# A spectral and windowed convolution block on eight cores: six edits to column fills, squares, low halves and output

## The chip, the cores and the metric

The program runs on all 8 cores of one Trainium2 chip, each core working on its own 2 of the 16 images; the cores share no data. The metric is the device time of one execution in microseconds (us), that of the slowest core. In each core TensorE (PE) multiplies and writes to PSUM, which has 8 banks of 128 x 512 fp32; VectorE (DVE), ScalarE (ACT) and GpSimd (POOL) compute; SyncE (SP) issues most of the transfers. Weight loads of TensorE are listed as PEld.

## The reference

For every image x (32 channels, 128 x 128, fp32), with gn a normalization of each channel over its pixels:

```python
x = x + spectral(gn(x))   # rfft2, a 32x32 channel mix of the 2 x 32 x 32 lowest frequencies, irfft2
x = x + window(gn(x))

def window(x):
    q  = conv3x3_depthwise(conv1x1(x, q_w))
    kv = conv7x7_depthwise(conv1x1(x, kv_w));  k, v = split(kv)
    out = unpatchify(ifft2(fft2(patches8x8(q)) * fft2(patches8x8(k))).real)
    mu = out.mean(channels); var = ((out - mu) ** 2).mean(channels)
    out = (out - mu) / sqrt(var + 1e-5) * ln_w + ln_b
    return conv1x1(out * v, proj_w) + proj_b
```

## The kernel before

One hand-written program per core with one list of instructions per engine. The order on each engine is the order of the calls in the source, and semaphores (`wait_ge`, `then_inc`) tie the engines together. No scheduler moves anything.

**First residual.** Stage 1 transforms both images (`pe_stage1`), the channel mix multiplies by 16 MB of weights (`pe_mix`), and the result goes out to HBM and comes back turned, as tile `Y`. Then, per image, `pe_rows` (L697, matmuls at L709) makes the inverse row transform, ScalarE copies it (`act_rows`, L1067, at L1072), and `pe_cols` (L713, matmuls at L724) makes eight fills of a PSUM bank, each of which VectorE adds to the image (L1357) and ScalarE squares for the statistics (L1082). `COL_BANK` (L78) names the banks that the fills of an image take in turn: 2 banks for image 0 and 3 for image 1.

**Filter tables T.** Between and behind these stands `pe_taps` (L964, matmuls at L981): 16 fills (`T_FILLS`) that turn filter taps into frequency tables. Fill f needs the copy of fill f-4, by ScalarE (L1233) or VectorE (L1539). Fills 0 to 3 stand ahead of the rows, 4 to 7 behind image 0's columns, 8 to 15 behind the first four column fills of image 1.

**Split into halves.** The normalized image is written as fp16 high half `xh` (ScalarE, `act_xh`, L1085) and low half `xl` = x - xh (VectorE, `dve_xl`, L1396), in the pieces that `x_split` (L413) lists: four column ranges, of which the third is 10 of the 17 tiles of 8 columns wide. `sp_xs` (L467) sends them to `xs` in 13 transfers, and SP then issues the load of the 2 MB table `toep_v` (L581). Then `pe_pw` (L735, matmuls at L755) makes the 1x1 convolutions in 28 bank fills for each half of the channels, evacuated by ScalarE (L1116) and VectorE (L1413). Column fills 4 to 7 of image 1 are inserted there.

**Body of an image** (`pe_body` L867, `act_body` L1137, `dve_body` L1480). Filters and products run unit by unit (L765, L826). Then the channel statistics: VectorE sums, TensorE folds (L893), VectorE subtracts the mean in four passes of 128 x 1024 (L1504, semaphore `cen`), ScalarE squares in eight steps of 128 x 512 into the two tiles `tmp` in turn (L1168, semaphore `sq_made`), TensorE sums each step (`pe_var`, L830, matmuls at L835, semaphore `sq_used`), and ScalarE takes the root. Step k waits for the sum of step k-2, which frees its tile. Behind that VectorE inverts the root (L1511) and normalizes, scales and gates in one unbroken list of passes; in image 0's body the low halves of image 1 (`dve_xl(1)`) stand ahead of the inversion. TensorE makes the v filters meanwhile (L765), then `pe_warm` (L916, matmuls at L919) issues idle-time matmuls whose result nobody reads; their number is `WARM["turn"]` (L116). Last, `pe_turn` (L848) and `pe_project` (L861) alternate eight times, VectorE adds each result (L1445), and SP sends out a quarter of the image after every second one, as 4 transfers of 32 partitions (L514).

Of the kernel before, what the change touches and what calls it, by code (L numbers as in the profile page):

```python
# [32 lines left out]
NCORES = 8  # L33
# [44 lines left out]
COL_BANK = ((6, 0), (4, 5, 6))  # L78
# [152 lines left out]
def build(nc, x, x_by_row, mix_w, w1x1, taps_qk, toep_v, small_w,  # L231
# [5 lines left out]
    with ctx:  # L237
# [100 lines left out]
        tmp = [sb(ctx, f"tmp{i}", [P, BANK]) for i in range(2)]  # L338
# [43 lines left out]
        xh_made = sem("xh_made"); xl_made = sem("xl_made"); x1c_made = sem("x1c_made"); normal = sem("normal")  # L382
# [30 lines left out]
        def x_split(t, i):  # L413
# [6 lines left out]
                     for a, z in ((1, h), (h, PB))] +  # L420
# [46 lines left out]
        def sp_xs(sp, b, d):  # L467
# [16 lines left out]
            sp.wait_ge(xl_made, b + d + 1)  # L484
            sp.wait_ge(pads_zero, n + 2)
# [6 lines left out]
        def sp_body(sp, b, last):  # L492
# [17 lines left out]
            for q in range(OUT_PARTS):  # L510
                sp.wait_ge(pj_added, b * 8 + 8 // OUT_PARTS * (q + 1))
                part = slice(PIX // OUT_PARTS * q, PIX // OUT_PARTS * (q + 1))
                for hl in range(HL):
                    sp.dma_start(out[b].rearrange("c (l r) w -> l c (r w)", l=HL)[hl][:, part],  # L514
                                 x1[b][hl * C:(hl + 1) * C, part]).then_inc(out_done, 16)
            if last:
                sp.wait_ge(out_done, (b + 1) * OUT_PARTS * 64)
# [82 lines left out]

        def pool_residual(pool, n):
# [13 lines left out]
        def _(pool):  # L615
# [26 lines left out]
            pool_pads(pool, 2)  # L642
            pool_residual(pool, 2)
# [69 lines left out]
        def pe_cols(i, f):  # L713
# [6 lines left out]
            if f >= n:  # L720
                pe.wait_ge(x1_added, 8 * i + f - n + 1)
            for r in range(2):
# [144 lines left out]
        def pe_body(b, last_image):  # L867
# [29 lines left out]
            for k in range(8):  # L897
# [89 lines left out]
        def _(pe):  # L987
# [149 lines left out]
        def act_body(act, b, last_image):  # L1137
# [23 lines left out]
            for k in range(8):  # L1161
                act.wait_ge(cen, b * 4 + k // 2 + 1)
                if k >= 2:
                    act.wait_ge(sq_used, b * 8 + k - 1)
                else:
                    if due(b * 8):
                        act.wait_ge(pj_filled, b * 8)
                nc.scalar.activation(by_half(tmp[k % 2][:, :]),  # L1168
# [483 lines left out]
```

## Time and profile before

| what | value |
|---|---|
| median of 3 runs | 343.33 us (343.05 to 358.64) |
| profiled execution, its own time | 343.91 us |
| span of its slowest core (core 5) | 342.1 us |
| spans of the eight cores | 330.0 to 342.1 us |
| TensorE busy / VectorE / ScalarE / GpSimd | 84% / 49% / 52% / 6% of the span |
| granted TensorE clock, mean of core 5 | 0.949 of full |

The span runs from the first to the last instruction of a core, and the profiled execution's own time has 1.8 us around it. The rows of core 5 are the ones to read for the time of the program, unless another core is named. A share of busy time averages stages that wait for different things, so each edit has to be read in its own stage. The granted clock of a stretch lies between 1.00 (2.4 GHz) and 0.50 (1.2 GHz).

### The profile page before, as it was taken

The page shows a single profiled execution, that of the slowest core. Times are in us where ns is not written, and L with a number is a line of the kernel's source. Part 1 is how long each engine was busy: PE and PEld are TensorE (multiplying, and loading weights), DVE is VectorE, ACT ScalarE, POOL GpSimd, SP SyncE. Part 2 cuts the span into 40 slices and gives each one's busy share as a digit, 9 for nine tenths or more (in the row PEclk, how much of TensorE's full clock was granted, in tenths as well). Part 3 has the DMA queues.
Part 4 walks back from the last instruction along what each step waited for, and adds up shares of the span by engine and source line. Part 5 has one row for each costly group of instructions (what it writes and reads, how often), then busy time and mean ns, then how long its engine had stood idle before and what let it go on. Part 6 is the DMA issues. An engine that isn't in the chain of part 4 may idle for free.

```text
span 342.1 us, 8869 instructions; the slowest of 8 cores (330.0 to 342.1 us)
## 1 busy us (share of the span) xinstructions
PE 288.3 (84%) x3858; PEld 206.9 (60%) x3858; DVE 167.1 (49%) x293; ACT 176.9 (52%) x329; POOL 21.2 (6%) x37
## 2 busy tenths in 40 slices
PE   0989869675639868999999988989999999979794
PEld 0957647454637858865577634667865586535573
DVE  1946413212006657725357279925803383557633
ACT  1457545121225938646686754724856694354421
POOL 4000001113000140000000000000040000000000
PEclk9999989989678989989999999989999999999989
DMA  6999998996899289714540461925155422200026
GB/s 160 276 361 327 332 333 300 335 251 167 277 241 296 65 171 193 255 28 118 127 105 6 119 132 33 187 49 148 35 138 126 115 58 64 62 2 0 2 76 170
DMA packets 28310, 53.38 MB, mean 156 GB/s; under 512 B 4072, under 2 KB 18536, under 8 KB 25192
## 3 DMA queue, kind: packets, MB, share of 16 engines
q1 hardware_dynamic: 27440, 52.26, 56.5%
q8 instruction: 30, 0.49, 0.6%
q10 hardware_dynamic: 576, 0.30, 0.4%
q0 software_dynamic: 256, 0.26, 0.3%
q14 instruction: 8, 0.07, 0.1%
HBM read 32.49 MB, written 5.24 MB: 110 GB/s over the span
## 4 chain that ended last, share of the span: by engine, by line
PE 64%; DMA 13%; ACT 10%; DVE 5%; issue 3%; SPq 2%; POOL 0%; ACTq 0%; DVEq 0%; POOLq 0%
PE bank L765 26%; DMA Wm<-in_mix_w 8%; PE bank L755 7%; PE bank L861 6%; PE bank L724 6%; PE bank L668 4%; PE bank L826 4%; PE bank L848 3%; PE bank L681 2%; ACT xk L1116 2%; PE bank L709 2%; PE bank L835 2%; DMA xt<-in_x_by_row 2%; ACT tmp L1168 1%; DMA spectra<-ys 1%
## 5 line engine op out<-in xcount | busy, mean ns | idle before, releaser
L765 PE MATMUL bank<-xk,T 128*64 128x256 f32 x768 | 96.0, 403 | 1.7 <-ACT xk L1116 1.1
L765 PEld LDWEIGHTS bank<-xk,T 128*64 128x64 f32 x768 | 57.9, 138 | 40.3 <-issue 10.0
L1152 ACT ACTIVATE qks<-bank 64x512 f32<-64x512 f32 x64 | 37.9, 592 | 31.5 <-PE bank L765 31.1
L1421 DVE TENSOR_TENSOR qks<-qks 128x512 f32<-128x512 f32 x32 | 20.5, 688 | 42.8 <-DMA qks<-qks 42.7
L755 PE MATMUL bank<-w,xs 96*128 96x48 f16 x1088 | 33.4, 183 | 3.0 <-ACT xk L1116 1.1
L755 PEld LDWEIGHTS bank<-w,xs 96*128 96x128 f16 x1088 | 30.8, 96 | 7.5 <-issue 2.9
L1413 DVE COPY xk<-bank 128x480 f32<-128x480 f32 (+1 forms) x52 | 30.1, 623 | 10.6 <-PE bank L755 10.4
L1116 ACT ACTIVATE xk<-bank 128x480 f32<-128x480 f32 x60 | 32.0, 573 | 3.7 <-PE bank L755 3.0
L1357 DVE SCALAR_TENSOR_TENSOR x<-bank,x 128x512 f32<-128x512 f32 x16 | 11.1, 692 | 28.6 <-PE bank L724 28.4
L939 PE MATMUL bank<-Wm,bd 128*32 128x128 f32 x512 | 17.9, 287 | 7.8 <-issue 4.7
L668 PE MATMUL bank<-fh_sb,xt 128*128 128x128 f32 x128 | 17.7, 306 | 8.0 <-DMA xt<-in_x_by_row 7.8
L668 PEld LDWEIGHTS bank<-fh_sb,xt 128*128 128x128 f32 x128 | 17.2, 221 | 8.1 <-issue 8.1
L1445 DVE TENSOR_TENSOR x<-bank,x 128x256 f32<-128x256 f32 x32 | 12.1, 420 | 20.5 <-PE bank L861 20.4
L939 PEld LDWEIGHTS bank<-Wm,bd 128*32 128x32 f32 x512 | 14.8, 116 | 11.7 <-issue 7.9
L709 PE MATMUL bank<-tables_sb,Y 128*32 128x64 f32 x512 | 12.9, 269 | 10.3 <-DMA Y<-spectra 6.3
L1181 ACT ACTIVATE tmp<-bank 128x512 f32<-128x512 f32 x16 | 9.4, 598 | 22.2 <-PE bank L848 22.2
L861 PE MATMUL bank<-tmp,small_w_sb 64*128 64x256 f32 x128 | 20.1, 441 | 0.5 <-ACT tmp L1181 0.5
L1347 DVE TENSOR_TENSOR ys<-ys,bank 128x256 f32<-128x256 f32 x16 | 6.0, 418 | 26.9 <-PE bank L960 26.9
L709 PEld LDWEIGHTS bank<-tables_sb,Y 128*32 128x32 f32 x512 | 12.4, 193 | 10.6 <-issue 10.6
L826 PE MATMUL bank<-qks,tables_sb 128*64 128x512 f32 x64 | 16.6, 592 | 0.0
L1222 ACT COPY by_im<-bank 128x256 f32<-128x256 f32 x16 | 5.2, 375 | 22.0 <-PE bank L939 22.0
L1133 ACT ACTIVATE o_sb<-o_sb,small_w_sb 128x256 f32<-128x256 f32 x24 | 12.2, 589 | 8.3 <-DVE o_sb L1478 8.3
(106 smaller groups left out, 359.3 us busy)
## 6 DMA issues: line engine op xcount, KB each, us to landing
Wm<-in_mix_w SPq DMA_DIRECT2D x16, 1024.0 KB, 27.4
xt<-in_x_by_row SPq DMA_DIRECT2D x8, 512.0 KB, 12.4
x<-in_x SPq DMA_DIRECT2D x4, 1024.0 KB, 15.7
qks<-qks SPq DMA_DIRECT2D x64, 64.0 KB, 2.0
qks<-qks SPq DMA_DIRECT2D x32, 128.0 KB, 2.3
out_y<-x SPq DMA_DIRECT2D x32, 128.0 KB, 2.2
xs<-xh SPq DMA_DIRECT2D x12, 272.0 KB, 6.0
basis<-in_basis SPq DMA_DIRECT2D x4, 784.0 KB
```

Source lines behind the costliest of these rows:

```text
L668: last = nc.tensor.matmul(bank[f % 4][:, c * P:(c + 1) * P], xt[i][:, 4 * f + c, :], fh_sb[:, :], start=True, stop=True)
L709: last = nc.tensor.matmul(bank[ROW_BANK[f]][32 * s:32 * s + 32, o * 64:(o + 1) * 64], Y[:, :, 8 * f + o], eh_sb[:, s * 64:(s + 1) * 64], s ...
L724: last = nc.tensor.matmul(bank[COL_BANK[i][f % n]][:, r * 256:(r + 1) * 256], (rows_sb, rows_early)[i][q // 8][:, q % 8].rearrange("p l o ...
L755: last = nc.tensor.matmul(bank[PW_BANK[r % 4]][:, k * GC:(k + 1) * GC], xs[:, p, PS * rb:PS * rb + WR, :].rearrange("k r c -> k (r c)"), w ...
L765: last = nc.tensor.matmul(bank[to][64 * e:64 * e + 64, i * NP:(i + 1) * NP], T[:, g * GC + ch, t, :], xk[:, ch, :, t:t + PB].rearrange("p ...
L826: last = nc.tensor.matmul(bank[6 + u % 2][64 * e:64 * e + 64, :], inv_sb[:, PP * e:PP * e + PP], KS[e][u % RING], start=True, stop=True)
L861: last = nc.tensor.matmul(bank[PJ_BANK[jc % 2][s]][:, 0:NP], projw_sb[half, e * P:(e + 1) * P], tmp[jc % 2][half, :].rearrange("p (j e n) ...
L939: last = nc.tensor.matmul(mix_bank(n, half, qp)[32 * g:32 * g + 2 * MIX, at * 4 * C:(at + 1) * 4 * C], bd[n % 2][:, K8 * g + K8 // 2 * hal ...
L1116: nc.scalar.activation(o, i, ACT.Copy).then_inc(pw_act, 1)
L1152: last = nc.scalar.activation(dst[e][u % RING][64 * e:64 * e + 64], bank[4 + ty][64 * e:64 * e + 64, :], ACT.Copy)
L1413: nc.vector.tensor_copy(o, i).then_inc(pw_dve, 1)
L1421: last = nc.vector.tensor_tensor(KS[e][u % RING], QQ[e][u % RING], KS[e][u % RING], ALU.mult)
```

## The change

Six edits go in together.

- **Columns of image 0** take three banks in turn: `COL_BANK[0]` becomes (6, 0, 7). The third fill waits for VectorE's copy of table fill 3, which was in bank 7.
- **T fills 8, 9 and 10** move ahead of image 1's first four column fills on TensorE.
- **Squares** are made in four steps of 128 x 1024 instead of eight of 128 x 512. The steps take turns in `both_tmp` (the two old tiles as one) and in two free banks' worth of `qks`.
- **Low halves.** `x_split` has five pieces: the wide third one is cut at tile 12 (`XL_SPLIT`). In image 1, GpSimd makes the last two pieces (`pool_xl`), a quarter of the low half, after `mu_filled`; SP waits for both engines.
- **Warm matmuls** ahead of the turn: 16 instead of 10, each of them two instructions.
- **Output** leaves as the tile lies in SBUF, one transfer of 128 partitions for each quarter, and the host puts the pixels in order.

```diff
-COL_BANK = ((6, 0), (4, 5, 6))
+COL_BANK = ((6, 0, 7), (4, 5, 6))
-XH_SPLIT = 6
+XH_SPLIT, XL_SPLIT = 6, 12
-WARM = {"mix": 8, "last_quarter": 5, "spectra": 4, "late_spectra": 4, "turn": 10}
+WARM = {"mix": 8, "last_quarter": 5, "spectra": 4, "late_spectra": 4, "turn": 16}
...
-        tmp = [sb(ctx, f"tmp{i}", [P, BANK]) for i in range(2)]
+        both_tmp = sb(ctx, "both_tmp", [P, 2 * BANK])
+        tmp = [both_tmp[:, i * BANK:(i + 1) * BANK] for i in range(2)]
+        deviation = [both_tmp[:, :], qks[:, 5:7].rearrange("p a n -> p (a n)")]
...
-                     for a, z in ((1, h), (h, PB))] +
+                     for a, z in ((1, h), (h, XL_SPLIT), (XL_SPLIT, PB))] +
...
             sp.wait_ge(xl_made, b + d + 1)
+            if b + d > 0:
+                sp.wait_ge(xl_made_pool, b + d)
...
-                for hl in range(HL):
-                    sp.dma_start(out[b].rearrange("c (l r) w -> l c (r w)", l=HL)[hl][:, part],
-                                 x1[b][hl * C:(hl + 1) * C, part]).then_inc(out_done, 16)
+                sp.dma_start(out[b][:, part], x1[b][:, part]).then_inc(out_done, 16)
...
+        def pool_xl(pool, i):
+            pool.wait_ge(mu_filled, i)
+            pool.wait_ge(normal, 2 * i + 2)
+            pool.wait_ge(xh_made, 2 * i + 2)
+            for (dst, src), (hi, _) in list(zip(x_split(xl, i), x_split(xh, i)))[3:]:
+                last = nc.gpsimd.tensor_tensor(dst, src, hi, ALU.subtract)
+            last.then_inc(xl_made_pool, 1)
...
             if f >= n:
                 pe.wait_ge(x1_added, 8 * i + f - n + 1)
+            elif COL_BANK[i][f] == T_BANK[3]:
+                pe.wait_ge(t_dve, T_DVE.index(3) + 1)
...
-            pe.wait_ge(sq_made, b * 8 + k + 1)
-            for e in range(2):
-                last = nc.tensor.matmul(bank[7][64 * e:64 * e + 64, 0:NP], pair_sb[:, :],
-                                        tmp[k % 2][:, e * NP:(e + 1) * NP], start=(k == 0), stop=(k == 7))
+            pe.wait_ge(sq_made, b * 4 + k + 1)
+            for h in range(2):
+                for e in range(2):
+                    at = h * BANK + e * NP
+                    last = nc.tensor.matmul(bank[7][64 * e:64 * e + 64, 0:NP], pair_sb[:, :],
+                                            deviation[k % 2][:, at:at + NP], start=(k + h == 0), stop=(k + h == 4))
...
             pe_rows(1)
+            pe_taps(range(LATE_T, LATE_T + 3))
             for f in range(4):
                 pe_cols(1, f)
-            pe_taps(range(LATE_T, T_FILLS))
+            pe_taps(range(LATE_T + 3, T_FILLS))
...
-            for k in range(8):
-                act.wait_ge(cen, b * 4 + k // 2 + 1)
+            for k in range(4):
+                act.wait_ge(cen, b * 4 + k + 1)
                 if k >= 2:
-                    act.wait_ge(sq_used, b * 8 + k - 1)
+                    act.wait_ge(sq_used, b * 4 + k - 1)
...
-            for k, ((dst, src), (hi, _)) in enumerate(zip(x_split(xl, i), x_split(xh, i))):
+            pieces = list(zip(x_split(xl, i), x_split(xh, i)))
+            for k, ((dst, src), (hi, _)) in enumerate(pieces[:3] if i > 0 else pieces):
```

TensorE behind the row transform of image 1, before (L709 rows, L724 columns, L981 table fills 8 to 10):

```order
L709 MATMUL bank<-tables_sb,Y 32x64 x127
L724 MATMUL bank<-tables_sb,o_sb 128x256 [waits bt_made]
L724 MATMUL bank<-tables_sb,o_sb 128x256 x5
L724 MATMUL bank<-tables_sb,o_sb 128x256 [waits x1_added]
L724 MATMUL bank<-tables_sb,o_sb 128x256
L981 MATMUL bank<-tq,basis 128x64 [waits t_act,basis_in2]
L981 MATMUL bank<-tq,basis 128x64 x15
```

The same place in the change (L722 rows, L999 table fills, L739 columns):

```order
L722 MATMUL bank<-tables_sb,Y 32x64 x127
L999 MATMUL bank<-tq,basis 128x64 [waits t_act,basis_in2]
L999 MATMUL bank<-tq,basis 128x64 x15
L999 MATMUL bank<-tq,basis 128x64 [waits t_act]
L999 MATMUL bank<-tq,basis 128x64 x15
L999 MATMUL bank<-tq,basis 128x64 [waits t_act]
L999 MATMUL bank<-tq,basis 128x64 x15
L739 MATMUL bank<-tables_sb,o_sb 128x256 [waits bt_made]
```

Three table fills now stand where TensorE waits for ScalarE's copy of the rows (`bt_made`); five stay behind the columns.

## Rows read from the trace of the kernel before

**Rows 1.** Spans and mean granted clock, all cores; core 5's line.

```profile
core 5: 342.1 us, clock 0.949
```

**Rows 2.** Timeline of core 5, image 1: start, us, engine, line [idle before <-releaser].

```profile
310.16 1.75 DVE L1511 RECIPROCAL tmp<-tmp 128x256 f32<-128x256 f32 x1 [4.62 <-ACT tmp L1174]
318.05 2.50 PE L919 MATMUL bank<-ident_sb 128*128 128x128 f32 x20
322.24 1.16 PE L848 MATMUL bank<-ident_sb,o_sb 128*128 128x128 f32 x8 [1.70 <-DVE o_sb L1471]
```

**Rows 3.** Window of core 5 behind that turn: busy times, PEclk, DMA share, GB/s.

```profile
324.60:328.00 3.40, 3.40 (x17) 1.95 (x13) 0.76 (x2) 0.60 (x1) 0.00 (x0) 0.57 0.00 0
```

**Rows 4.** Timelines, image 0: turn and next stage, core 5, then core 6.

```profile
223.24 1.16 PE L848 MATMUL bank<-ident_sb,o_sb 128*128 128x128 f32 x8 [1.69 <-DVE o_sb L1471]
...
237.48 0.67 PE L755 MATMUL bank<-w,xs 96*128 96x48 f16 x20
...
222.45 1.17 PE L848 MATMUL bank<-ident_sb,o_sb 128*128 128x128 f32 x8 [1.70 <-DVE o_sb L1471]
...
235.16 0.67 PE L755 MATMUL bank<-w,xs 96*128 96x48 f16 x20
```

**Rows 5.** Squares of image 1, core 5's timeline; last, a group by line.

```profile
300.93 4.62 DVE L1504 TENSOR_TENSOR o_sb<-o_sb,bank 128x1024 f32<-128x1024 f32 x4 [1.22 <-PE bank L893]
307.19 1.17 PE L835 MATMUL bank<-tmp,tables_sb 128*64 128x256 f32 x8 [0.27 <-ACT tmp L1168]
308.41 0.38 ACT L1172 ACTIVATE tmp<-bank 128x256 f32<-128x256 f32 x1 [0.75 <-PE bank L835]
...
L1100 ACT ACTIVATE xh<-x 128x2560 f16<-128x2560 f32 x2 | 4.9, 2426 | 0.0
```

**Rows 6.** TensorE in the 1x1 convolutions: core 1, a window of it (DMA share, GB/s last), core 5.

```profile
142.93 1.22 PE L755 MATMUL bank<-w,xs 96*128 96x48 f16 x35 [1.94 <-issue]
...
142.00:144.00 2.00, 1.07 (x35) 0.97 (x35) 0.79 (x2) 0.54 (x2) 0.00 (x0) 1.00 0.06 25
...
144.39 0.77 PE L755 MATMUL bank<-w,xs 96*128 96x48 f16 x24 [0.29 <-issue]
```

**Rows 7.** Column and table fills on core 5: timeline, one chain row, VectorE's adds.

```profile
100.71 10.07 PE L724 MATMUL bank<-tables_sb,qks 128*128 128x256 f32 x32 [1.13 <-ACT qks L1072]
123.03 5.25 PE L724 MATMUL bank<-tables_sb,o_sb 128*128 128x256 f32 x16 [3.12 <-ACT o_sb L1072]
128.12 3.90 PE L981 MATMUL bank<-tq,basis 98*128 98x64 f16 x128
...
136.34 1.82 PE bank L724 x8
...
L1357 DVE SCALAR_TENSOR_TENSOR x<-bank,x 128x512 f32<-128x512 f32 x16 | 11.1, 692 | 28.6 <-PE bank L724 28.4
```

**Rows 8.** First filters behind the convolutions, timelines: core 5, core 6, core 0.

```profile
146.21 5.51 PE L765 MATMUL bank<-xk,T 128*64 128x256 f32 x32 [0.59 <-DVE xk L1413]
...
144.23 6.64 PE L765 MATMUL bank<-xk,T 128*64 128x256 f32 x32 [0.56 <-DVE xk L1413]
...
139.99 3.96 PE L765 MATMUL bank<-xk,T 128*64 128x256 f32 x32 [0.59 <-DVE xk L1413]
```

**Rows 9.** The end, core 5: SP's last issues; issue groups, KB, us to landing.

```profile
339.06 0.89 SPq L514 DMA_DIRECT2D out_y<-x  x2
...
xt<-in_x_by_row SPq DMA_DIRECT2D x8, 512.0 KB, 12.4
...
out_y<-x SPq DMA_DIRECT2D x32, 128.0 KB, 2.2
```

**Rows 10.** Low halves: VectorE and SP in core 5's timeline; GpSimd's group.

```profile
206.47 4.67 DVE L1403 TENSOR_TENSOR xl<-x,xh 128x160 f16<-128x160 f32 x4
219.47 1.46 SPq L473 DMA_DIRECT2D xs<-xl  x1
...
L610 POOL TENSOR_SCALAR x<-x,gst 128x4096 f32<-128x4096 f32 x2 | 7.5, 3760 | 8.4 <-DVE xl L1403 8.2 <-issue 0.2
```

More of the change, by code:

```diff
@@ L381, in build @@
         gn_std = sem("gn_std"); res_bias = sem("res_bias"); ln_std = sem("ln_std")
-        xh_made = sem("xh_made"); xl_made = sem("xl_made"); x1c_made = sem("x1c_made"); normal = sem("normal")
+        xh_made = sem("xh_made"); xl_made = sem("xl_made"); xl_made_pool = sem("xl_made_pool"); x1c_made = sem("x1c_made"); normal = sem("normal")
         xs_in = [sem(f"xs_in{hl}") for hl in range(HL)]
@@ L512, in sp_body @@
                 part = slice(PIX // OUT_PARTS * q, PIX // OUT_PARTS * (q + 1))
[L513 to L515 removed]
+                sp.dma_start(out[b][:, part], x1[b][:, part]).then_inc(out_done, 16)
             if last:
[L517 removed]
+                sp.wait_ge(out_done, (b + 1) * OUT_PARTS * 16)
         def load_basis(sp, n):
@@ L642, in _ @@
             pool_pads(pool, 2)
+            pool_xl(pool, 1)
             pool_residual(pool, 2)
@@ L1160, in act_body @@
                 act_o(act, b, 6 + half)
-            for k in range(8):
-                act.wait_ge(cen, b * 4 + k // 2 + 1)
+            for k in range(4):
+                act.wait_ge(cen, b * 4 + k + 1)
                 if k >= 2:
-                    act.wait_ge(sq_used, b * 8 + k - 1)
-                else:
+                    act.wait_ge(sq_used, b * 4 + k - 1)
+                elif k == 0:
                     if due(b * 8):
                         act.wait_ge(pj_filled, b * 8)
-                nc.scalar.activation(by_half(tmp[k % 2][:, :]),
-                                     o_sb[:, :, 2 * k:2 * k + 2, :].rearrange("p s c n -> p c s n"),
+                nc.scalar.activation(deviation[k % 2].rearrange("p (c s n) -> p c s n", c=4, s=2),
+                                     o_sb[:, :, 4 * k:4 * k + 4, :].rearrange("p s c n -> p c s n"),
                                      ACT.Square).then_inc(sq_made, 1)
-            act.wait_ge(sq_used, b * 8 + 8)
+            act.wait_ge(sq_used, b * 4 + 4)
             nc.scalar.activation(chsum, bank[7][:, 0:NP], ACT.Copy).then_inc(var_copied, 1)
@@ L1644 @@
         args[name] = nc.dram_tensor(f"in_{name}", shape, F16 if a.dtype == np.float16 else F32, kind="ExternalInput").ap()
-    args["out"] = nc.dram_tensor("out_y", [B, C, H, W], F32, kind="ExternalOutput").ap()
+    args["out"] = nc.dram_tensor("out_y", [B, P, PIX], F32, kind="ExternalOutput").ap()
     build(nc, **args)
@@ L1650 @@
     r = run_bass_kernel_spmd(nc, in_maps, core_ids=list(range(NCORES)))
-    return np.concatenate([r.results[core]["out_y"] for core in range(NCORES)], 0)
+    y = np.concatenate([r.results[core]["out_y"] for core in range(NCORES)], 0)
+    return y.reshape(BATCH, HL, C, HQ, W).transpose(0, 2, 1, 3, 4).reshape(BATCH, C, H, W)
```

## The prediction

> **What bounds the kernel.** I read the spans first: core 5 is the slowest with 342.1 us at a mean clock of 0.949 [rows 1]. The profiled execution took 343.91 us, 0.58 above the median of 343.33; I sum against core 5 and take the sum off the median. Then the chain of waits: it lies mostly on TensorE, but at a few places another engine sets the pace, and the edits sit at these. So I read each place in the timeline.
>
> The places are these. (a) From the inverted root to the turn VectorE works without a pause, and TensorE waits for it: the inversion starts at 310.16, the turn at 322.24; TensorE has its v filters and the 10 warm matmuls (20 instructions, 2.50 us) done at 320.55 and then stands still for 1.70 us [rows 2]. (b) Right behind that turn the clock falls: 0.57 of full over 3.4 us [rows 3]. (c) In the squares, centring, squaring and summing follow one another from 300.93 to 308.41 [rows 5]. (d) In the 1x1 convolutions TensorE stops in the middle of a bank fill, where no semaphore is waited for: 1.94 us on core 1 and 0.29 us on core 5 [rows 6]. (e) At the end SP issues four transfers one behind the other, the last at 339.95 [rows 9].
>
> **The warm matmuls.** 12 more instructions for each image at 2.50/20 = 0.125 us are 1.5 us; they lie in the 1.70 us of idle time and end at 322.05, 0.19 ahead of the turn [rows 2]. They cost nothing while VectorE is the later one; without that cover they would cost 1.5 us each time. What they may bring is read from two cores. Core 5 needs 237.48 - 223.24 = 14.24 us from the turn of image 0 to the next stage; core 6, whose idle time ahead was the same 1.70 us but whose clock stayed up, needs 235.16 - 222.45 = 12.71 [rows 4]. The drop costs 1.53 us, and image 1 shows it again at the same place [rows 2, 3]. The idle time is the one thing ahead of the drop that is not there in the full-clock stretches, and it shrinks from 1.70 to about 0.2 us. So I take 2 x 1.5 = -3.0 us; the bounds are 0 (it drops all the same, as on core 6 it did not) and -3.1.
>
> **Squares in 1024 steps.** Now 8 squares and 8 sums end at 308.36 [rows 5]. VectorE's four centring passes have a pitch of 4.62/4 = 1.15 us and end at 305.55. ScalarE makes 2560 elements in 2.426 us, so 1024 take between 0.97 (pro rata) and, with a fixed part, 1.1 us: I take 1.07, less than the pitch. So the fourth square starts with the end of the centring and ends at 306.7. TensorE's four matmuls on it (8 instructions, 1.17 us as those at 307.19) end at 307.93. That is -0.42 us for an image. The sums themselves, 1.17 for each step against a pitch of 1.15, just keep up; were they to fall behind by 0.1 each, -0.1 would be left. Removed are four semaphore waits, and the new tile in `qks` frees nothing and waits for nothing. All that follows on VectorE and TensorE moves forward alike: 2 x 0.42 = -0.85 us. Bounds: -0.2 and -1.2.
>
> **Low halves.** Alone, this edit is worth nothing, but it keeps the last one alive. In image 0's body VectorE has centring and low halves done at 206.47 + 4.67 = 211.14 [rows 10], when the root is just there; with an earlier root the low halves would be late next and eat the 0.42. A quarter less (about 1.2 us) ends them at 209.9. GpSimd starts at about 202 and has 1120 elements; at the 0.92 us per 1000 of its one-input pass they take 1.0 us, at four times that 4 us [rows 10]. SP is then free for the low-half loads 1.2 us sooner; the last was issued at 219.47 and the convolutions that read it start at 237.48 [rows 4, 10], so even GpSimd at 15 us is covered. The fifth piece costs ScalarE and VectorE one instruction more, about 0.1 us, on the path of image 1's rows in the early stage. Cost 0.1, counted below.
>
> **Columns, image 0.** 8 fills (32 instructions) take 10.07 us; two fills at full clock take 1.82 [rows 7]. VectorE's add is 0.69 and, with its hand-overs, just misses the 0.91 of the other bank's fill, by some 0.1 us a time at full clock; the first three fills run at half clock and do not wait. So -0.3 us; bounds 0 and, were every excess over 4 x 1.82 a bank wait, -2.8.
>
> **T fills.** 8 fills take 3.90 us, so three take 1.46; they move into 3.12 us in which TensorE waits for ScalarE [rows 7]. The column fills behind then may keep their clock: 5.25 us for four against 2 x 1.82 = 3.64 [rows 7]. Locally that is -0.8 (the copies by VectorE and ScalarE are late next) to -2.4 us. **I do not count it.** TensorE would only come earlier to the standstill of (d). On core 1 that one ended at 142.93, when the transfers had died down to a DMA share of 0.06 [rows 6]; what had died down is the 2 MB table load, the last that SP issues in this stage. I read it as instructions of TensorE queued behind that load. Its end is set by SP's list, which starts from the high halves, and moves only with the columns (-0.3) and the extra piece (+0.1). Core 5 has 0.29 us of slack there [rows 6], so for both edits together I take -0.25; bounds +0.1 and -2.6.
>
> Against this reading stands a rule. The Trainium skill, "DMA: Bandwidth & Descriptors", section "Queues, rings and completion order", says that a DMA engine with work on several queues goes round them and changes at packet boundaries. By that, instructions would get their turn in the midst of the table load, and the standstill would not be tied to its end; this is rival 1.
>
> **Output.** Four issues of some 0.43 us become one. Now the last one is issued at 339.52 and, with a landing of 2.2 us, ends at about 341.7; the first is issued at 339.95 - 4 x 0.43 = 338.2 and lands at 340.4 [rows 9]. So three quarters of the bytes take 1.3 us behind the first. One transfer issued at 338.2 gains 1.3 if it lands as a 128 KB one does, and nothing if its bytes flow no faster than now. I take -0.4 us, nearer to the present flow; the low bound is -1.3, and the high one is rival 5. Image 0's output is not on the path.
>
> **Sum.** -3.0 - 0.85 - 0.25 - 0.4 = -4.5 us, and 343.33 - 4.5 = **338.8 us**. Core 6 does not get the first term. It is 237.48 - 235.16 = 2.3 us ahead of core 5 behind image 0's turn [rows 4], and 1.5 more behind image 1's; less the 3.0 it stays 0.8 ahead, so core 5 still sets the time.
>
> **Rivals.**
> 1. *The standstill moves with TensorE* (the rule above). For it: on core 5 it was 0.29 us only. Against it: core 1. The T fills then bring -0.8 to -2.4 more: 336.4 to 338.0 us. Chance 0.18.
> 2. *The clock still drops behind the turn*, in one or both images; also the case in which the change does not do what it says. For it: ScalarE's first copy still leaves TensorE without work between turn and projection. +1.5 or +3.0: 340.3 or 341.8 us. Chance 0.17.
> 3. *The saved time turns into a longer standstill, and the clock falls longer.* The first 32 filter instructions behind it take 3.96 us at full clock, 5.51 on core 5, 6.64 on core 6 [rows 8]. If core 5 comes to be like core 6: +1.1, 339.9 us. Chance 0.12.
> 4. *GpSimd keeps VectorE out.* The Trainium skill, "SBUF — State Buffer", section "Who interferes with whom", says that a VectorE instruction with two SBUF inputs and a GpSimd one that reads SBUF exclude each other. Centring has only one SBUF input, and the low halves start at 206.47, when even the 4 us subtraction has ended. If it does block: +1 to +4 in image 0, 339.8 to 342.8. Chance 0.03.
> 5. *The single output transfer is slow* (the other side). The only other transfers with this shape, 512 KB over 128 partitions, landed 12.4 us after their issue in the median [rows 9]. That would put the end at 338.2 + 12.4 = 350.6 instead of 342.1: +8.5 in place of -0.4, 347.7 us, slower than before. It decides from a landing of 8.0 us. Against it: those stood in a full queue, and at the end the queue is empty. Chance 0.04.
>
> **Numbers.** The forecast has 0.46, its own range 337.4 to 339.9 (output -1.3 to 0, squares -0.2 to -1.2). The range for 8 in 10 takes in rival 3, nearly all of 1 and of 2, and leaves out 5 and the case that 1 comes with the best of every bound: **336.6 to 341.5**. Faster by over 2% (below 336.5; about what a measurement of this kernel can tell from no change) needs rival 1 with its clock gain and a good output: 0.14. Slower by over 2% (above 350.2) needs rival 5 at its worst or something unseen: 0.03. Within 2%: 0.83.
>
> **What the profile after would show.** PEclk of 1.00 behind both turns on most cores, 12.7 us from the turn of image 0 to the next convolutions, 32 warm instructions ending within 0.3 us of the turn; if they end behind VectorE's last gate, they cost. The squares from first centring to the copy of their sum in 7.1 instead of 7.5 us. Table fills 8 to 10 ahead of the columns, columns of image 1 in 3.7 to 5.3 us, and a longer stop in the convolutions that ends with the table load; were that stop as short as before, the forecast is too high by the T fills' 0.8 to 2.4. The low halves on VectorE in 3.4 us, the GpSimd subtraction in 1 to 4. One output issue at the end, landing 3 to 3.5 us later. The forecast is wrong in kind if the clock rows show drops at new places.

## The result and the profile after

The changed kernel took 339.1 us in the median (338.21 to 341.38, 4 runs) and the kernel before 343.25 beside it (343.05 to 358.64, 4 runs). In some executions, whatever the kernel, the cores of a die have a lower clock and the time is longer, as in the 358.64; without these the ratio is 0.9855, 95% interval 0.9812 to 0.9899: faster by 1.0 to 1.9%, so within the 2% of the forecast. Forecast were 338.8 and a range of 336.6 to 341.5. The profiled execution took 338.21 us, 5.7 less than the one before (343.91), and core 5 is again the slowest. Its line among the spans:

```profile
core 5: 336.4 us, clock 0.949
```

**The turns.** Timeline of TensorE on core 5, image 0 and then image 1 (start, us, line, operation, idle before and what ended it):

```profile
217.40 3.84 PE L937 MATMUL bank<-ident_sb 128*128 128x128 f32 x32
221.59 1.16 PE L866 MATMUL bank<-ident_sb,o_sb 128*128 128x128 f32 x8 [0.35 <-DVE o_sb L1491]
...
314.70 3.84 PE L937 MATMUL bank<-ident_sb 128*128 128x128 f32 x32
318.90 1.16 PE L866 MATMUL bank<-ident_sb,o_sb 128*128 128x128 f32 x8 [0.36 <-DVE o_sb L1491]
```

The 32 warm instructions end 0.35 us ahead of the turn, in place of the 1.70 of [rows 2]. The window of core 5 behind image 1's turn (busy times of the five engines, then the granted clock, the DMA share, GB/s) answers to [rows 3]: 1.00 where 0.57 stood.

```profile
322.40:331.00 8.60, 8.60 (x64) 6.11 (x62) 3.78 (x10) 3.06 (x6) 0.00 (x0) 1.00 0.30 122
```

From image 0's turn to the next stage it is 12.70 to 12.71 us on all eight cores; before, it was 14.24 on cores 1 to 5 and 12.7 on cores 0, 6 and 7 [rows 4].

**The squares.** Timelines of VectorE, TensorE and ScalarE on core 5, image 1:

```profile
298.13 4.62 DVE L1524 TENSOR_TENSOR o_sb<-o_sb,bank 128x1024 f32<-128x1024 f32 x4 [1.22 <-PE bank L911]
...
300.50 1.08 PE L853 MATMUL bank<-both_tmp,tables_sb 128*64 128x256 f32 x8 [1.31 <-ACT both_tmp L1187]
...
302.82 1.06 ACT L1187 ACTIVATE qks<-o_sb 128x1024 f32<-128x1024 f32 x1
305.07 0.38 ACT L1191 ACTIVATE both_tmp<-bank 128x256 f32<-128x256 f32 x1 [1.18 <-PE bank L853]
```

From the first centring to the copy of the sum it is 305.07 - 298.13 = 6.94 us, against 7.48 in [rows 5]. A square of 1024 elements takes 1.06 us, a sum 1.08.

**The low halves.** Core 5, image 0's body; VectorE, then GpSimd:

```profile
200.83 4.62 DVE L1524 TENSOR_TENSOR o_sb<-o_sb,bank 128x1024 f32<-128x1024 f32 x4 [1.22 <-PE bank L911]
205.36 3.39 DVE L1423 TENSOR_TENSOR xl<-x,xh 128x160 f16<-128x160 f32 x3
209.52 1.75 DVE L1531 RECIPROCAL both_tmp<-both_tmp 128x256 f32<-128x256 f32 x1 [0.76 <-ACT both_tmp L1193]
...
200.88 2.53 POOL L610 TENSOR_TENSOR xl<-x,xh 128x1024 f16<-128x1024 f32 x2 [2.17 <-PE bank L911]
```

VectorE needs 3.39 us instead of 4.67 [rows 10] and then waits 0.76 for the root. GpSimd's subtraction runs beside the centring, which keeps its 4.62 us; it ends at 203.41, before VectorE starts on its own low halves.

**Columns, table fills, convolutions.** TensorE on core 5:

```profile
98.36 0.68 PE L722 MATMUL bank<-tables_sb,Y 128*32 128x64 f32 x13 [3.33 <-issue]
100.17 9.38 PE L739 MATMUL bank<-tables_sb,qks 128*128 128x256 f32 x32 [1.13 <-ACT qks L1091]
...
120.87 1.60 PE L999 MATMUL bank<-tq,basis 98*128 98x64 f16 x48
122.31 3.70 PE L739 MATMUL bank<-tables_sb,o_sb 128*128 128x256 f32 x16
129.81 3.33 PE L770 MATMUL bank<-w,xs 96*128 96x48 f16 x110 [0.83 <-DVE T L1559]
139.60 1.77 PE L770 MATMUL bank<-w,xs 96*128 96x48 f16 x57 [0.51 <-DMA xs<-xl]
142.46 1.58 PE L770 MATMUL bank<-w,xs 96*128 96x48 f16 x35 [1.09 <-issue]
144.67 5.94 PE L780 MATMUL bank<-xk,T 128*64 128x256 f32 x32 [0.63 <-ACT xk L1135]
```

The 3.12 us of idle time ahead of image 1's columns are gone, and they take 3.70 instead of 5.25 us [rows 7]. The convolutions start at 129.81, 3.04 us sooner. But the stop without a releaser is now 1.09 us instead of 0.29 [rows 6], a wait of 0.51 for the low halves' transfer is new, and the first filters, at a lower clock, take 5.94 instead of 5.51 [rows 8]. They start at 144.67, only 1.54 us sooner. (The first row shows a stop of the same kind, 3.33 us, in the row transform of image 0; before the change it was 4.08 us there. More on both below.)

**The end.** VectorE's last addition is followed by the end of the span after 3.05 us (3.9 before). A 512 KB output transfer lands 2.6 us after its issue in the median:

```profile
out_y<-x SPq DMA_DIRECT2D x8, 512.0 KB, 2.6
```

Where the 5.7 us of core 5 come from, as starts of the stages:

| stage, core 5 | before | after | sooner by |
|---|---|---|---|
| columns of image 0 | 100.71 | 100.17 | 0.54 |
| columns of image 1 | 123.03 | 122.31 | 0.72 |
| convolutions, image 0 | 132.85 | 129.81 | 3.04 |
| filters, image 0 | 146.21 | 144.67 | 1.54 |
| channel mean, image 0 | 200.76 | 199.66 | 1.10 |
| turn, image 0 | 223.24 | 221.59 | 1.65 |
| convolutions, image 1 | 237.48 | 234.30 | 3.18 |
| channel mean, image 1 | 299.76 | 296.97 | 2.79 |
| turn, image 1 | 322.24 | 318.90 | 3.34 |
| end of the span | 342.10 | 336.40 | 5.70 |

So 1.10 us come from everything ahead of image 0's mean (0.54 of it from before the first edit, where the stop in the row transform was 0.75 us shorter), 0.55 from each of the two stretches from mean to turn, 1.53 from image 0's turn, 2.36 from image 1's turn and the end; and 0.39 is lost between, in image 1's body.

### The profile page after: what moved, and what is told of

It reads as the page before. It is cut to its first block, busy times and chain, and to the rows that moved or that the text cites. A ratio compares the mean times of both kernels' runs of the same rounds, so it can differ in the third digit from the quotient of the medians.

```text
span 336.4 us, 8881 instructions; the slowest of 8 cores (329.4 to 336.4 us)
## 1 busy us (share of the span) xinstructions
PE 287.9 (86%) x3882; PEld 208.3 (62%) x3882; DVE 165.8 (49%) x293; ACT 177.1 (53%) x323; POOL 23.8 (7%) x39
## 4 chain that ended last, share of the span: by engine, by line
PE 60%; DMA 14%; ACT 9%; SPq 7%; DVE 5%; issue 4%; POOL 0%; ACTq 0%; DVEq 0%; POOLq 0%
PE bank L780 25%; DMA Wm<-in_mix_w 7%; PE bank L770 6%; PE bank L879 5%; PE bank L681 4%; SPq L475 4%; PE bank L841 3%; PE bank L739 3%; PE bank L866 3%; DMA xs<-xl 2%; PE bank L694 2%; PE bank L722 2%; ACT xk L1135 2%; DMA xt<-in_x_by_row 2%; PE bank L957 1%
## 5 line engine op out<-in xcount | busy, mean ns | idle before, releaser
L957 PE MATMUL bank<-Wm,bd 128*32 128x128 f32 x512 | 18.9, 296 | 8.2 <-issue 4.3
L957 PEld LDWEIGHTS bank<-Wm,bd 128*32 128x32 f32 x512 | 15.0, 118 | 12.4 <-issue 7.6
L722 PE MATMUL bank<-tables_sb,Y 128*32 128x64 f32 x512 | 13.8, 294 | 9.6 <-DMA Y<-spectra 6.2
L722 PEld LDWEIGHTS bank<-tables_sb,Y 128*32 128x32 f32 x512 | 13.4, 182 | 9.9 <-issue 8.1
L1200 ACT ACTIVATE both_tmp<-bank 128x512 f32<-128x512 f32 x16 | 9.4, 598 | 19.1 <-PE bank L866 19.1
L879 PE MATMUL bank<-both_tmp,small_w_sb 64*128 64x256 f32 x128 | 17.9, 400 | 0.5 <-ACT both_tmp L1200 0.5
```

The costliest lines, as they stand in the source:

```text
L722: last = nc.tensor.matmul(bank[ROW_BANK[f]][32 * s:32 * s + 32, o * 64:(o + 1) * 64], Y[:, :, 8 * f + o], eh_sb[:, s * 64:(s + 1) * 64], s ...
L879: last = nc.tensor.matmul(bank[PJ_BANK[jc % 2][s]][:, 0:NP], projw_sb[half, e * P:(e + 1) * P], tmp[jc % 2][half, :].rearrange("p (j e n) ...
L957: last = nc.tensor.matmul(mix_bank(n, half, qp)[32 * g:32 * g + 2 * MIX, at * 4 * C:(at + 1) * 4 * C], bd[n % 2][:, K8 * g + K8 // 2 * hal ...
```

## The experiments

Each kernel differs from the changed kernel in what its diff shows, but for e12, which is the changed kernel itself, and e2, which is the kernel before with one edit. Times are compared as ratios to the kernel before, run beside them on the same chip; e6, e7, e8 and e10 were executed once, so that only their stage lengths are used. The first four ran on one chip, the others on a second one. There the clock of most cores was lower until about 176 us and full behind it; windows of core 1 of e12, with the clock third from the end:

```profile
130.00:176.00 46.00, 44.19 (x552) 30.06 (x549) 21.58 (x42) 28.48 (x56) 0.55 (x1) 0.81 0.58 137
184.00:235.00 51.00, 47.39 (x358) 30.37 (x357) 32.48 (x50) 27.07 (x44) 3.32 (x6) 1.00 0.49 108
```

Lengths ahead of 184 us are therefore compared among cores of the same clock there, called high (image 1's four column fills in 3.70, 3.72, or 5.2 us and more with a passing drop) and low (4.47 or 4.49, in three cores 5.80). Two cores of e1, on the first chip, were low too. Behind that, the lengths from mean to turn and from turn to next stage repeat to about 0.02 us on all cores of both chips where the clock does not fall, so that one profile tells the size of an edit there. Image 1's body spreads over 0.2 to 0.3 us, and the last stretch is up to 1 us longer on single cores.

### Warm matmuls

**e1, 10 instead of 16.**

```diff
-"turn": 16}
+"turn": 10}
```

> The changed kernel with 10 warm matmuls ahead of the turn again instead of 16. Theory (the idle time of TensorE ahead of the turn drops its clock behind it): the idle time goes from 0.36 back to 1.7 us, PEclk falls to 0.5 for some 3 us behind the turn on most cores, and the stretch from the turn of image 0 to the next convolutions takes 14.2 us there instead of 12.7; 2 x 1.5 = 3.0 us longer than the changed kernel, about 0.995 of the kernel before. Rival (the clock stayed up for another cause, such as the squares in four steps): 12.7 us on all cores and no change against the changed kernel, about 0.986 of before.

Measured: median 342.16 us, ratio 0.9909 [0.9861, 0.9957]. The idle time of 1.70 us is back on all cores. The drop is back on core 1 in both images and on core 5 in image 0: 3 of 16 turns. Core 1, image 0:

```profile
221.62 1.16 PE L866 MATMUL bank<-ident_sb,o_sb 128*128 128x128 f32 x8 [1.69 <-DVE o_sb L1491]
223.01 2.08 PE L879 MATMUL bank<-both_tmp,small_w_sb 64*128 64x256 f32 x8 [0.23 <-ACT both_tmp L1200]
225.02 1.12 PE L866 MATMUL bank<-ident_sb,o_sb 128*128 128x128 f32 x4
```

The second row takes 2.08 instead of 1.13 us; from the turn to the next stage it is 14.22 us. So the idle time of 1.70 us makes the drop possible, not certain: with the other edits in place it came in 3 of 16 turns, in the kernel before in 11 of 16.

**e2, the kernel before with 16.**

> The kernel before with 16 warm matmuls as its only edit. Theory: no drop of the clock behind either turn, 12.7 us from the turn of image 0 to the next convolutions, 3.0 us less in all: 0.991 of before. Rival (the six edits work only together): no change, 1.000.

Measured: 341.57 us, ratio 0.9947 [0.9894, 1.0000]. All eight cores need 12.70 or 12.71 us behind image 0's turn, and 18.3 to 18.5 from image 1's turn to the end (19.8 to 20.1 on cores 0 to 5 before): the drop is gone in 16 of 16. The two terms, 1.53 us each, come from this edit alone. The mean ratio asks for somewhat less than 3 us in the time; the interval holds both.

**e10, 13.**

> 13 warm matmuls instead of 16, all else as in the changed kernel: about 0.9 to 1.1 us of idle time ahead of each turn, between 1.70 (10, where the clock fell behind 5 of 16 turns in the changed kernel with 10) and 0.35 (16, where it fell behind none of 32 in two runs). If the drop comes by how long TensorE stands idle, few or no drops here, 0 to 2 of 16. If any idle time over 0.35 us will do, 5 or more of 16, each 1.5 us. The stages are otherwise unchanged, 12.7 us from the turn to the next where it does not fall.

The 5 turns named there were a miscount; there are 3. Core 5, image 0:

```profile
218.98 3.17 PE L937 MATMUL bank<-ident_sb 128*128 128x128 f32 x26
223.17 1.17 PE L866 MATMUL bank<-ident_sb,o_sb 128*128 128x128 f32 x8 [1.03 <-DVE o_sb L1491]
```

With 1.03 us of idle time the clock fell behind none of the 16 turns. Where between 1.03 and 1.70 it begins to fall is open, and 0 beside 3 of 16 is weak evidence that 13 is as good as 16.

### Table fills and the stop in the convolutions

**e3, table fills 8 to 10 back behind the columns.**

```diff
-            pe_taps(range(LATE_T, LATE_T + 3))
...
-            pe_taps(range(LATE_T + 3, T_FILLS))
+            pe_taps(range(LATE_T, T_FILLS))
```

> The changed kernel with table fills 8 to 10 behind image 1's four column fills again. Theory (the standstill in the convolutions ends with the table load, whenever TensorE comes): the convolutions start 0.8 to 2.4 us later, but the standstill is shorter by the same, it ends at the same distance from SP's table load, and the time stays within 0.3 us of the changed kernel, save for where the clock falls. Rival (the standstill moves along with TensorE): 0.8 to 2.4 us slower than the changed kernel, 0.990 of before.

Measured: 341.47 us (337.24 to 342.94, 4 runs), too scattered for a verdict. In its trace the idle time ahead of image 1's columns is back. Means over the eight cores, counted from the end of image 0's columns: the convolutions start after 21.13 us against 20.59 in the changed kernel, the filters after 35.20 against 34.68, the mean after 88.96 against 88.60. So the move is worth about 0.5 us at the filters and 0.4 behind them, not the 3 us that core 5 alone seems to show. The eight cores of the changed kernel lie between 33.0 and 35.6 us at the filters, so half a microsecond between two such means is not clear of chance, and it decides between neither expectation. Of the 3 us, 1.55 lay in a clock drop within its columns (5.25 against 3.70), which most other cores didn't have before.

**e4, the table load behind unit 0's swaps.** It takes the 2 MB load out of the stretch of the convolutions.

```diff
+                if b == 0 and u == 0:
+                    sp.dma_start(T[:, 2 * C:3 * C, :, :], ...).then_inc(toep_in, 16)
...
-            sp.dma_start(T[:, 2 * C:3 * C, :, :], ...).then_inc(toep_in, 16)
```

> The changed kernel with the 2 MB load of table T's v part issued by SP behind the first unit's swaps in image 0's body, some 16 us later, instead of right behind the last xs load. Theory (instructions of TensorE queue behind the table load): the standstill of 1.1 to 1.9 us behind the 57th matmul instruction of the last convolutions is gone or under 0.3 us, and with less idle time the clock falls on fewer cores there: 1 to 3 us faster than the changed kernel, 0.980 of before. Rival (the standstill comes from the xs loads or from TensorE's own fetching): the same standstill at the same place, no gain; the load beside the swaps may cost up to 1 us.

Measured: 345.45 us, ratio 1.0011 [0.9950, 1.0072]. The stop is gone on all eight cores, and from the convolutions to the filters it is 12.60 to 12.73 us (12.8 to 15.5 in the changed kernel). But the body grew from 53.9 to 59.7 us in the mean. TensorE on core 5:

```profile
152.72 3.91 PE L781 MATMUL bank<-xk,T 128*64 128x256 f32 x32
161.66 1.98 PE L842 MATMUL bank<-qks,tables_sb 128*64 128x512 f32 x4 [5.03 <-DVE qks L1442]
163.42 5.74 PE L781 MATMUL bank<-xk,T 128*64 128x256 f32 x32
```

The swaps of unit 1 were issued behind the load and landed about when it did (157.8 us and later, the load at 158.5); VectorE waited 10.1 us for them on this core (8.0 to 11.0 on the eight), TensorE 5.03 for VectorE, and then took 5.74 us where the filters before had taken 3.91.

**e11, the load behind unit 5's swaps,** where SP issues nothing for some 10 us (`u == GU - 1` in place of `u == 0` above).

> The 2 MB table load is issued behind the swaps of image 0's unit 5 instead of ahead of unit 0's: SP issues nothing from 175.8 to 185.8 there, the load needs about 8 us at the 276 GB/s seen in e4, and its readers (v filters) run from about 196. Theory (instructions queue behind the load, and in e4 the swaps queued behind it too): no standstill in the first convolutions, 12.6 us from them to the filters instead of 13 to 15.5, the body as long as in the changed kernel (53 to 55 us), so 1 to 2.5 us faster than it, about 337.5. If instructions queue behind the load wherever it is: a stop of TensorE of up to 8 us between 176 and 186, slower by 0 to 6 us. If the load's place does not matter (the standstill in the convolutions has another cause): stops of 0.5 to 1.8 us as before and no change.

Measured: 347.11 us, ratio 1.0014 [0.9964, 1.0063]. The first convolutions run through on all cores but for 0.23 and 0.20 us on two. The stop has moved to the second ones, right where the load now is: 1.31 to 3.53 us on the eight cores. Core 5, timeline and then windows (clock, DMA share, GB/s last):

```profile
168.44 6.79 PE L771 MATMUL bank<-w,xs 96*128 96x48 f16 x225 [0.42 <-ACT xk L1136]
177.64 0.46 PE L771 MATMUL bank<-w,xs 96*128 96x48 f16 x7 [2.41 <-issue]
178.68 6.34 PE L781 MATMUL bank<-xk,T 128*64 128x256 f32 x32 [0.58 <-ACT xk L1136]
```

```profile
175.00:177.50 2.50, 0.22 (x9) 0.11 (x5) 0.79 (x2) 0.39 (x1) 0.00 (x0) 0.93 0.80 328
177.50:180.00 2.50, 1.78 (x13) 1.10 (x15) 1.86 (x4) 0.57 (x1) 0.00 (x0) 0.50 0.04 13
```

TensorE stands still for 2.41 us while the transfers run at 328 GB/s and goes on as they die down; the first filters then take 6.34 instead of 3.96 us at a clock of 0.50. The second of the three expectations held. Of the change's gain nothing was left.

**e13, the load in 8 pieces** of 256 KB, one behind the swaps of each of units 0 to 4 and 6, two behind unit 5's.

```diff
+                if b == 0 and u < UNITS - 1:
+                    for p in ((u,) if u < GU - 1 else (5, 6) if u == GU - 1 else (7,)):
+                        sp.dma_start(T[:, 2 * C + C // 8 * p:2 * C + C // 8 * (p + 1), :, :], ...).then_inc(toep_in, 16)
...
-                pe.wait_ge(toep_in, 16)
+                pe.wait_ge(toep_in, 128)
```

> The table load is cut into 8 transfers of 256 KB, about 1 us each, one behind the swaps of each of image 0's units 0 to 4 and 6 and two behind unit 5's. Theory (instructions of TensorE and swaps queue behind what has been issued, so a stop is as long as the transfer ahead): no stop in either convolution stage longer than about 1 us, swaps at most 1 us later, which unit by unit is hidden or costs up to 0.5 us; from the first convolutions to the mean 65.5 to 68 us against 68 to 70 in the changed kernel, ratio to the kernel before 0.980 to 0.986. If not the load's length but its bytes matter wherever they flow, the same time is lost in small stops: 68 to 71 us and a ratio of 0.986 to 0.995. If the swaps have no slack at all, 8 x 1 us are lost: 74 us and a ratio over 1.00.

Measured: 342.44 us (341.41 to 344.10) against 345.12 before (343.63 to 346.35), 0.992 by the medians, without an interval. There is no stop of 0.2 us or more in the first convolutions on any core; in the second ones there are stops of 0.20, 0.26 and 1.08 us on cores 0, 1 and 5; from the convolutions to the filters it is 13.4 to 13.5 us on seven low cores, the least that e12 had at that clock (13.4 to 16.4). The body gave it back: 57.8 us against 57.0. The reason stands in all eight traces; core 1:

```profile
194.49 2.09 PE L782 MATMUL bank<-xk,T 128*64 128x256 f32 x16 [0.90 <-DMA T<-in_toep_v]
```

The last piece came 0.90 us too late for the v filters here, and 0.80 to 1.17 us too late on every core. From the convolutions to the mean the eight cores took 70.9 to 72.1 us, the six low ones of e12 69.8 to 74.7: the spread is gone and the mean is the same (71.3 in both). By time and ratio that is the second expectation, but the loss was one wait for the last piece and not many small stops.

**e14, as e13 with image 0's output in four transfers.**

> As e13, and image 0's output in four transfers for each quarter as in the kernel before, image 1's in one. With four throughout (e8) image 1's body took 62.3 us from the next stage to the mean, with one 62.6. If image 0's output is what makes the difference, 62.3 here and 62.6 in e13, with 17.5 us from the turn to the end in both: 0.3 us faster than e13. If it was image 1's output or chance, 62.6 here.

Measured: 341.42 us, ratio 0.9904 [0.9871, 0.9938], which overlaps the 0.9855 [0.9812, 0.9899] of the changed kernel and the 0.9871 [0.9794, 0.9947] that e12 had on this chip. Nothing here beats the changed kernel. Image 1's body took 62.3 us as in e13, not 0.3 less than it.

**What the stop waits for.** The traces keep every DMA packet, and among them some 30 on a core of 16 KB each that the profile calls "instruction". They name neither the engine that the packet serves nor the DMA engine that moves it, but the times agree:

| kernel, core, place | stop | packet | TensorE goes on | table load lands |
|---|---|---|---|---|
| before, 1, first convolutions | 1.94 | 140.70 to 141.63 | 142.93 | 144.39 |
| changed, 5, first convolutions | 1.09 | 140.06 to 141.10 | 142.46 | 144.19 |
| e11, 5, second convolutions | 2.41 | 175.16 to 176.07 | 177.64 | 178.86 |
| before, 5, row transform of image 0 | 4.08 | 96.22 to 97.49 | 98.91 | not issued yet |

Behind 90 us the 14 profiles hold 258 stops without a releaser of 0.2 us or more, and each ends 1.1 to 1.8 us behind the end of such a packet, however long it lasted. The load makes the packet late: counted from the start of the first convolutions it starts after 6.3 to 7.1 us on all cores of e4, and after 9.0 to 12.7 us in the 51 cases with the load at its old place and a stop behind the 57th instruction. So what TensorE waits for is, as closely as the traces can show it, the fetch of its instructions. It does not wait for the whole load: in those 51 cases the packet starts 2.2 to 4.7 us before the load lands, and TensorE mostly goes on ahead of that. The longest stops of this kind are those in the row transform of image 0, 2.1 to 5.0 us on every core of every kernel (mean 3.5); no edit here touches them.

### Yardstick, squares, low halves, columns, output

**e12, the changed kernel again.**

> The changed kernel once more, unchanged, as the yardstick for the runs beside it on this chip, and to see which of its stage lengths repeat. By my reading of its first trace 12.7 us from the turn to the next stage, 21.93 from the mean to the turn and 62.6 from there to image 1's mean return on all 8 cores; the column and convolution stages, where clock and transfers differ from core to core, may move by 2 us. Ratio to the kernel before 0.980 to 0.990.

Measured: 343.71 us, ratio 0.9871 [0.9794, 0.9947]. All the stage lengths behind image 0's mean are those of the first profile; the stop was 0.7 to 2.5 us on four cores and not there on the others.

**e6, squares in 8 steps of 512 as before.**

> Squares and sums in 8 steps of 512 as before, all else as in the changed kernel. If the larger steps brought the 0.55 us seen from the mean to the turn in each image, this stage is 22.4 to 22.5 us long on all cores, in both images. If instead the quarter of the low halves brought it, it stays 21.93. For the 0.3 us that image 1's body lost (62.3 to 62.6 from the turn's end to the mean): it returns to 62.3 only if the squares had to do with it, which I doubt.

ScalarE on core 5, image 0:

```profile
206.38 1.15 ACT L1185 ACTIVATE both_tmp<-o_sb 128x512 f32<-128x512 f32 x2 [0.29 <-PE bank L851]
207.83 1.15 ACT L1185 ACTIVATE both_tmp<-o_sb 128x512 f32<-128x512 f32 x2 [0.29 <-PE bank L851]
```

From the mean to the turn all cores need 22.46 to 22.49 us in both images, against 21.92 to 21.93: the larger steps bring 0.55 us an image. Two steps of 512 take 1.15 us plus 0.29 of waiting for the sum, 1.44 for 1024 elements, more than VectorE's pitch of 1.15; one step of 1024 takes 1.06, less than it.

**e7, low halves all on VectorE, image 0's columns on two banks.**

```diff
-COL_BANK = ((6, 0, 7), (4, 5, 6))
+COL_BANK = ((6, 0), (4, 5, 6))
...
-            for k, ((dst, src), (hi, _)) in enumerate(pieces[:3] if i > 0 else pieces):
+            for k, ((dst, src), (hi, _)) in enumerate(pieces):
```

> Two edits undone at two places that do not touch: VectorE makes all five pieces of image 1's low halves, and image 0's column fills use two banks; all else as in the changed kernel. Low halves: centring and low halves on VectorE take 4.6 + 4.7 us instead of 4.6 + 3.4; by my reckoning they then end when the root is ready, 0.5 to 1.0 us late for it with the faster squares, so from the mean to the turn image 0 takes 22.4 to 22.9 us and image 1 stays at 21.93. If the low halves had been off the path all along, 21.93 in both. Columns: 10.0 us instead of 9.4 on core 5 by the prediction's term of 0.3 to 0.7; if the third bank did nothing, the lengths over the 8 cores are those of the changed kernel on this chip, 8.6 to 10.5.

Measured, in image 0: 22.37 or 22.38 us from the mean to the turn on all cores; in image 1: 21.92 or 21.93. VectorE on core 0:

```profile
205.47 4.74 DVE L1420 TENSOR_TENSOR xl<-x,xh 128x160 f16<-128x160 f32 x5
210.09 1.75 DVE L1528 RECIPROCAL both_tmp<-both_tmp 128x256 f32<-128x256 f32 x1
```

The inversion now follows the low halves without a wait. With them the squares' 0.55 us would have shrunk to 0.10 in image 0, so the quarter on GpSimd is worth 0.45. Image 0's columns: 10.66 us in the mean of six low cores, against 10.44 of the 46 low cores with three banks; among high cores 9.72 (18 with two banks, the kernel before and e2 included) against 9.21 (42 with three). The third bank brings 0.2 to 0.5 us in that stage; single cores differ by 2.5.

**e8, output in four transfers as before.**

> Output in four transfers again, all else as in the changed kernel. The last stretch, from image 1's turn to the end, was 17.5 us with one transfer and 18.3 to 18.5 in the kernel before with 32 matmuls on every core. If the single transfer brought that, the stretch is 18.3 to 18.4 again; if the host ordering or something else did, it stays 17.5. If image 0's output transfers beside image 1's first convolutions cost the 0.3 us in its body, this kernel has 62.3 there, else 62.6.

From image 1's turn to the end 18.3 to 18.8 us, against 17.44 to 17.57 on all cores of e12 and e10 (17.7 to 18.6 on single cores of other kernels with the single transfer): it brings 0.8 to 0.9. Image 1's body is back at 62.2 to 62.4 us. With e14's expectation missed, that is not the transfers themselves. SP's rows for the swaps tell more; core 5 of the changed kernel, image 1's units 6 and 7:

```profile
282.68 2.40 SPq L505 DMA_DIRECT2D qks<-qks  x4
285.14 1.38 SPq L510 DMA_DIRECT2D qks<-qks  x2
287.32 2.64 SPq L505 DMA_DIRECT2D qks<-qks  x4
290.01 1.30 SPq L510 DMA_DIRECT2D qks<-qks  x2
```

Four issues take 2.40 to 2.51 us nearly always. Unit 2's take 3.0 us or more in every kernel read; besides them those of one later unit take 2.64 or more. In the kernel before and in e8 it is unit 5, in the changed kernel, e6, e10 and e12 unit 7, in e13 unit 6, in e14 unit 4 (read on two to four cores of each). Between image 0's swaps and image 1's the kernel before issues 12 transfers more than the changed kernel, and a unit is 6 issues: 12 fewer, two units later. The 7 more issues of e13 take it one unit back, the 19 more of e14 three. So these later slow issues sit at a fixed distance in SP's list. In units 4 and 5 they are hidden, and in e13's unit 6 too. In the changed kernel unit 6's second pair takes 1.38 us instead of 1.20 as well, and VectorE, which waits for these swaps, reaches unit 6's 0.20 us and unit 7's 0.38 us later, counted from the start of the convolutions, than in the kernel before. Image 1's body is 62.2 to 62.4 us in the five kernels that have the slow issues earlier and 62.5 to 62.8 in the nine others. What makes SP slow at that distance the trace doesn't show.

## Why the prediction was right, and where it missed

- **Warm matmuls:** predicted 2 x -1.5, measured 2 x -1.53 on core 5, and e2 gives it to this edit alone. The 12 more instructions took 3.84 - 2.50 = 1.34 us, not 1.5. The step was that idle time leads to the drop; e1 and e10 add that 1.70 us do so only in some turns (11 of 16, 3 of 16) and 1.03 did in none of 16. Why the same 1.70 us did so more often in the kernel before is open. A core without the drop gains nothing, as core 6 was said not to.
- **Squares:** predicted -0.42, measured -0.55 an image. The square took 1.06 us, as taken, and the sums 1.08, not 1.17; the four sums no longer limited anything. The prediction's own terms give 305.55 + 1.07 + 1.17 = 307.79, which is -0.57; its 307.93 has 0.14 us that it does not name.
- **Low halves:** nothing alone, and 0.45 us of image 0's squares kept, as forecast; 3.39 us on VectorE (3.4 forecast), 2.53 on GpSimd (1.0 to 4.0), and VectorE was not kept out of its centring (rival 4); its low halves, with two SBUF inputs, never ran beside GpSimd's, so no run here shows whether they would have been. The Trainium skill, "SBUF — State Buffer", section "Who interferes with whom", excludes a VectorE instruction with two SBUF inputs and a GpSimd one that reads SBUF; centring has one, and the trace, 4.62 us beside GpSimd and 4.62 without, agrees.
- **Columns and table fills:** here the term of the sum was mis-sized: -0.25 was taken, and core 5 reached the filters 1.54 and the mean 1.10 us sooner. By the means over cores the third bank brought 0.2 to 0.5 (0.3 taken) and the T fills 0.4 to 0.5 (none taken), the latter not clear of chance; the rest is core 5's own, the 0.54 that it was early and its clock. The reason given, that TensorE would only come earlier to the stop, held for about half: of 3.04 us gained at the convolutions core 5 gave 1.50 back there. That the stop in the convolutions belongs to the load is shown by e4, e11 and e13: it goes where the load goes, and all but goes away when the load is cut. The step that missed is that the stop ends with the load: it ends 1.3 to 1.7 us behind an instruction packet that starts before the load lands. Rival 1 came about in part.
- **The rule on queues:** that instructions are held up by the load was read rightly, and the packets show it; that they stand behind all of it was not. The Trainium skill, "DMA: Bandwidth & Descriptors", section "Queues, rings and completion order", has a DMA engine go round its queues and change at packet boundaries. The trace agrees so far that the instruction packet of the changed kernel's core 5 started at 140.06, 4.1 us ahead of the load's landing. It came late all the same, and as the trace names no DMA engine, it does not tell whether it stood behind one packet of the load or behind all that its DMA engine had of it. So rival 1, in which the stop is not tied to the load's end, was in this point nearer to the packets than the reading that the sum went by.
- **Longer stop, longer clock fall (rival 3):** the first filters took 5.94 instead of 5.51 us, +0.43 of the +1.1.
- **Output:** predicted -0.4, measured -0.84, mis-sized. One transfer of 512 KB landed in 2.6 us, not 3 to 3.5, nearer to a 128 KB one (2.2); e8 confirms the size. Rival 5 fell: the 12.4 us of [rows 9] belonged to a full queue.
- **Not foreseen:** 0.3 us lost in image 1's body. The prediction counted the removed output issues as a gain for SP and did not ask where SP's slow issues would then come to lie.

The terms too small (squares 0.26, output 0.44, columns and fills 0.85 on core 5, which holds the 0.54 from ahead of the edits) and the loss of 0.39 add to -1.2 beside the forecast -4.5, which is the profile's -5.7. The medians differ by 4.15 and the ratio's interval spans 3.5 to 6.5 us, so the times alone tell neither from the forecast: that 338.8 lay 0.3 from the median owes something to what the profiled execution had and the others had not. Two slips in the working change nothing: the low end of the forecast's own range comes to 337.6 by the terms named for it, not 337.4, and 339.95 under (e) is the end of the last issue, which begins at 339.5.

## What to carry to other kernels

Idle time ahead of a stretch of TensorE work can cost more behind it than it lasts: filling 1.3 of 1.7 us with matmuls that nobody reads returned 1.5 us. A large transfer can hold up whatever is issued or fetched while it flows, the instructions of an engine without any semaphore on it included, so its place in the queue wants the same care as a wait; moving it moved the stop, and cutting it up removed nearly all of the stop but made the last piece late. Where the profile shows idle time with no releaser, look for an instruction packet just before its end. Where the lengths of a stage differ by 2 us between cores, read an early gain from means over all cores and not from the slowest one.

## What the runs showed of the hardware

- A stop of TensorE without a releaser, 0.2 to 3.5 us, that follows a 2 MB load from one stage to another. It ends 1.3 to 1.7 us behind the end of a 16 KB instruction packet. Where the clock fell behind it, it was 0.50 (core 5 of the changed kernel and of e11, core 6 of e12).
- Stops of the same kind, 2.1 to 5.0 us, in the row transform of image 0 in all 14 profiles.
- Swaps of 64 KB issued behind that load, on the same queue, were waited for 10.1 us on core 5 of e4, against at most 5.9 in the same image of the changed kernel.
- Slow DMA issues on SP (four in 2.64 us instead of 2.40) at a fixed number of issues, which a change elsewhere shifts onto a waited-for place.
- On the second chip a clock of 0.81 on most cores (0.77 and 0.79 on two cores of e1 on the first) over the middle of the span up to 176 us, 1.00 behind it, with the kernel before and the change alike: it hides edits ahead of 176 us, not those behind.
